# A 64-row matmul pass padded to 128 rows, and ScalarE's chunk loop of the convolution part written out

### What is the reference?

```python
t = einsum('bchw,oc->bohw', gn(x), w_in)              # 384 -> 384
tf = rfft2(patches_8x8(t)) * fft_filter               # per channel
t = conv_depthwise_3x3(irfft2(tf), w_dw)              # 384 channels
x1, x2 = t[:, :192], t[:, 192:]
g = gelu(x1) * x2                                     # 192 channels
x = x + einsum('bchw,oc->bohw', g, w_out)             # 192 -> 384
```

### What was edited?

The last pass of `out_block` multiplied rows 0 to 63 of `wout_lo[:, 1]` with the same rows of `g_half`. It now takes all 128 rows. Rows 64 to 127 of `wout_lo[:, 1]` are set to zero once, at the start, so that the low part of `g_half` in those rows adds nothing. ScalarE's steps of part C are all written out, with no inner loop; the image loop around them stays. `steps` returns ahead of its loop when there is nothing left to do.

```diff
@@ steps(eng, total, lo, hi, body)
             for c in range(lo):
                 body(c, c // 2, c, c % 2)
+            if lo >= hi:
+                return
             with eng.Fori(0, (hi - lo) // 2) as k:
@@ scalar engine, end of part C
-                steps(act, NCH + 2, 2, NCH - 2, part_c)
+                steps(act, NCH + 2, NCH + 2, NCH + 2, part_c)
@@ vector engine, start
-            split(wout_hi[:, :, :], wout_lo[:, :, :], wout_raw, 1.0)
+            link(split(wout_hi[:, :, :], wout_lo[:, :, :], wout_raw, 1.0))
+            nc.vector.tensor_scalar(wout_lo[HD:P, 1], wout_hi[HD:P, 1].bitcast(fp32), 0.0, None, ALU.mult)
@@ tensor engine, out_block
-                    nc.tensor.matmul(dst, wout_lo[0:HD, 1, cols], g_half[0:HD, :], start=False, stop=True).then_inc(s_out, 1)
+                    nc.tensor.matmul(dst, wout_lo[:, 1, cols], g_half[:, :], start=False, stop=True).then_inc(s_out, 1)
```

### What did one profiled run look like?

One profiled execution on the slowest core, in us unless ns is written; L12 is line 12 of the kernel. 1 busy time (PEld: TensorE's weight loads), 2 busy tenths in 40 slices (PEclk: granted clock), 3 DMA queues, 4 the chain that ended last, 5 costly groups with the idle time before them and its releaser, 6 DMA issues.

```text
span 4023.0 us, 61664 instructions
## 1 busy us (share of the span) xinstructions
PE 3573.4 (89%) x17808; PEld 3015.2 (75%) x17808; DVE 3182.7 (79%) x4878; ACT 1667.3 (41%) x2805; POOL 1796.2 (45%) x1114
## 2 busy tenths in 40 slices
PE   5988989889898898988989789897899979899798
PEld 5976769767796677966779666896668957699676
DVE  7976869768697686976879768797687976888777
ACT  2323634246342463425634255332553316533164
POOL 2553535435354343543435534454344544344443
PEclk9999989899899998999989999899998989999899
DMA  5213322133212332123321233213322132221322
GB/s 198 67 59 126 118 73 70 63 118 118 87 55 73 117 116 81 55 86 118 110 72 63 93 104 109 88 47 110 105 100 80 47 125 95 94 80 55 126 94 94
DMA packets 186273, 371.18 MB, mean 92 GB/s; under 512 B 7946, under 2 KB 9010, under 8 KB 185778
## 3 DMA queue, kind: packets, MB, share of 16 engines
q1 hardware_dynamic: 186034, 368.26, 26.6%
HBM read 267.56 MB, written 100.66 MB: 92 GB/s over the span
## 4 chain that ended last, share of the span: by engine, by line
PE 33%; issue 32%; POOL 18%; DVE 11%; ACT 3%; DMA 1%; POOLq 1%; DVEq 0%; ACTq 0%; SPq 0%
POOL t L443 9%; POOL x_lo L436 6%; PE bank L1231 5%; PE bank L1204 4%; PE bank L1197 4%; PE bank L1072 3%; PE bank L1073 3%; PE bank L1077 3%; POOL qn L480 3%; DVE bank L939 2%; DVE nrm L847 2%; DVE qt_lo L862 2%; DVE bn_x L908 2%; PE bank L1060 1%; PE bank L1151 1%
## 5 line engine op out<-in xcount | busy, mean ns | idle before, releaser
L443 POOL TENSOR_TENSOR t<-t 128x768 f32<-128x768 f32 x256 | 535.8, 2093 | 732.4 <-DVE t L783 732.4
L1073 PE MATMUL bank<-w_lo,x_hi 128*128 128x384 f32 x2322 | 795.8, 343 | 27.8 <-issue 27.8
L1072 PE MATMUL bank<-w_hi,x_hi 128*128 128x384 f32 x2322 | 793.8, 342 | 4.0 <-ACT x_hi L535 4.0
L939 DVE SCALAR_TENSOR_TENSOR bank<-big,wdw,bank 128x512 f32<-128x512 f32 x960 | 686.0, 751 | 107.8 <-PE bank L1231 104.2
L436 POOL TENSOR_TENSOR x_lo<-xa,x_hi 128x512 fp32r<-128x512 f32 x363 | 495.8, 1381 | 605.4 <-ACT x_hi L535 605.4
L504 POOL TENSOR_TENSOR prod<-prod 128x512 f32<-128x512 f32 x320 | 409.4, 1279 | 536.3 <-ACT prod L627 526.3
L540 ACT ACTIVATE t<-t 128x768 f32<-128x768 f32 x256 | 217.6, 850 | 931.5 <-POOL t L443 931.5
L1077 PE MATMUL bank<-w_hi,x_lo 128*128 128x384 f32 x2322 | 542.2, 342 | 0.5 <-POOL x_lo L436 0.5
L793 DVE SCALAR_TENSOR_TENSOR kt<-t 128x384 f32<-128x384 f32 x256 | 534.6, 2088 | 0.0
L1073 PEld LDWEIGHTS bank<-w_lo,x_hi 128*128 128x128 f32 x2322 | 444.0, 191 | 31.2 <-issue 31.2
L1072 PEld LDWEIGHTS bank<-w_hi,x_hi 128*128 128x128 f32 x2322 | 445.6, 192 | 4.4 <-ACT x_hi L535 4.4
(11 more groups left out here) (127 smaller groups left out, 6985.5 us busy)
## 6 DMA issues: line engine op xcount, KB each, us to landing
xr<-x SPq DMA_DIRECT2D x128, 768.0 KB, 4.7
xa<-x SPq DMA_DIRECT2D x66, 768.0 KB, 5.9
x_scratch<-xr SPq DMA_DIRECT2D x64, 768.0 KB, 3.5
xa<-x_scratch SPq DMA_DIRECT2D x64, 768.0 KB, 5.8
xr<-x_scratch SPq DMA_DIRECT2D x64, 768.0 KB, 4.8
out<-xr SPq DMA_DIRECT2D x64, 768.0 KB, 3.5
big<-x SPq DMA_DIRECT2D x8, 768.0 KB, 10.2
w_raw<-wqkv_t SPq DMA_DIRECT2D x1, 1728.0 KB, 7.1
```

The costliest lines, as they stand in the source:

```text
L443: nc.gpsimd.tensor_tensor(a, a, b[:, :, ::-1, :], ALU.add).then_inc(s_add, 1)
L939: nc.vector.scalar_tensor_tensor(dst, src, wdw[:, k, q:q + 1], so_far, ALU.mult, ALU.add)\
L1072: nc.tensor.matmul(dst, hi(k), whi(k), start=first and k == 0, stop=False)
L1073: nc.tensor.matmul(dst, hi(k), wlo(k), start=False, stop=False)
```

### How long did it take before?

| what | value |
|---|---|
| median of 3 runs | 4021.28 us (4017.39 to 4025.55) |
| the profiled execution | 4024.81 us, span 4023.0 us |
| TensorE (PE), matmuls | 3573.4 us busy, 89% |
| VectorE (DVE) | 3182.7 us, 79% |
| ScalarE (ACT) | 1667.3 us, 41% |
| GpSimd (POOL) | 1796.2 us, 45% |
| 900 to 920 us, in part C: PE, DVE, ACT, POOL busy | 19.96, 17.77, 14.14, 10.19 of 20 us |
| L1218, L1219, L1220: mean of one matmul record | 423, 425, 534 ns, 192 of each |
| ACT_TABLE_LOAD at L627 and at L604 | 16 each, 1283 ns each |

### Did it help?

The edit saved 1.6% of the run time.

The changed kernel takes 3959.89 us (median of 4 runs, 3957.17 to 3961.15) against 4022.99 us before (4017.39 to 4025.55, runs of the same comparison): a ratio of 0.9844, 95% interval 0.9827 to 0.9861, or 63.1 us less. The prediction was 3957 us, range 3938 to 3980.

The account below looks back on a forecast made before the run. TensorE was taken to pace the convolution part until VectorE's 17.8 us per chunk binds. 8 x (7.4 + 0.5 - 0.6 + 1.6) = 71 us, cut to 64 for new waits, gave 3957 us, range 3938 to 3980.

Parts of the forecast that it names:

- the switch of rows costs about 0.4 us: Convolution part, TensorE: going to the 64-row projection pass and back costs about 0.41 us, which 128 rows remove.
- a plain step would gain three such switches, 1.23 us: Chunk steps 2 to 7, TensorE busy throughout: 18 passes save 0.41 us each, 7.4 us per image.
- new waits on VectorE and ScalarE: Whole sum: some of the 71 us turns into waits for VectorE's filter products and ScalarE's copies, leaving 64.
- the loop's table load costs 1.6 us per image beyond the passes' saving: ScalarE's loop: 0.9 us once per image and about 1.2 at the first loop step, 0.4 already counted in the passes.
- Step 2, the first of the loop: First loop step, no projection giving TensorE other work: writing out the load saves about 1.2 us.
- the loop's entry brings the loads: ScalarE's loop begins each pass with a 1.28 us table load ahead of three products; written out, it is not needed.
- The forecast for the passes: Padded projection passes, per image: 7.4 us in steps 2 to 7, plus 0.5 in the last two, minus 0.6 before.
- that for the loop: ScalarE's steps written out without table loads: 1.6 us per image beyond the passes' saving.

### Why was the prediction right, and where its steps were not?

The total was right within 3 us (3957 forecast, 3959.9 measured), but that is partly luck: two of its terms were wrong in opposite directions. In what follows part C is the convolution part of an image with its steps 0 to 9, and a plain step is one in which the kernel before had no table load.

**That the switch of rows costs about 0.4 us: right.** The reasoning was that a 64-row pass among 128-row passes delays its own start and the start of what follows, and that padding removes this at no cost in columns. The stretch of four starts around the pass fell from 1.27 to 0.88 us, and the padded pass takes the 0.23 us of the others.

**That a plain step would gain three such switches, 1.23 us: wrong, it gained 0.39.** This is the step that failed. The prediction took TensorE, busy for 19.96 of 20 us, as the only limit and thought VectorE, at 17.8, far enough away; of its 71 us it set 7 aside for new waits on VectorE and ScalarE. But the order of waits, not the busy time, sets the limit: VectorE must have added a finished block to the image (the residual) before the projection's next block can enter the one output bank. The starts of TensorE's instructions in step 5 of the second image show it, padding against no padding and ScalarE's steps written out in both: the three switches shed 1.2 us, and 0.27 is given back ahead of the second group of filter passes, 0.40 at the second block, which waits for the residual of the first, and 0.20 at the third; with 0.06 more saved in smaller pieces, 20.17 us become 19.78. With half the rows of three filter products left out, 0.8 us less for VectorE per step, the loss at the second block was gone: a plain step of the changed kernel fell by 0.56 us, to 19.20, and the kernel by 31.0. In the kernel before, the same cut shortened a plain step by 0.17 us, and the kernel by 2.4. VectorE's turn took over as the limit when TensorE got faster.

**That the loop's table load costs 1.6 us per image beyond the passes' saving: too small.** With the steps written out alone and the 64-row pass kept, the kernel took 3996.4 us, 26.2 less than before: 3.3 us per image, where the prediction had 2.0 to 2.1 for this part alone. Step 4 lost 1.0 us, close to the 0.9 that the prediction read from the two step lengths, though not by the load ahead of the products alone: the loop has a load ahead of the gelu too, and TensorE's filter passes wait for that gelu. With copies as long as the first load in its place step 4 grew by only 0.3 us over straight code, with such copies at both places by 0.66. Step 2, the first of the loop, is the term that was mis-sized: it lost 2.7 us where 1.2 was forecast. What was missed there is the granted clock. The windows at the start of step 2 (us, busy time of PE, PEld, DVE, ACT and POOL, granted clock, DMA share, GB/s), in the kernel before, image 0 first and then image 1:

```profile
386.08:396.08 10.00, 7.71 (x35) 5.59 (x34) 8.76 (x14) 8.89 (x14) 4.35 (x5) 1.00 0.24 79
...
882.21:892.21 10.00, 7.87 (x30) 6.24 (x29) 8.09 (x12) 8.80 (x14) 4.35 (x5) 0.83 0.25 79
...
889.00:891.00 2.00, 2.00 (x6) 1.53 (x5) 1.81 (x4) 1.91 (x5) 0.50 (x1) 0.50 0.00 0
```

and the changed kernel:

```profile
867.75:877.75 10.00, 9.12 (x44) 7.00 (x44) 9.55 (x15) 8.13 (x14) 5.75 (x6) 1.00 0.25 79
```

The idle time of TensorE just ahead of it, in the kernel before and in the changed one:

```profile
886.88 0.91 PE L1197 MATMUL bank<-tb,t_mats 128*128 128x384 f32 x2 [2.13 <-ACT tb L591]
```

```profile
872.43 0.91 PE L1200 MATMUL bank<-tb,t_mats 128*128 128x384 f32 x2 [0.73 <-ACT tb L593]
```

With the load in front, TensorE stands still for 2.13 us, and in seven of eight images the clock is granted at 0.50, the lower of its two levels (1.2 against 2.4 GHz), soon after, which makes the step 1.2 us longer; in image 0 it stays at 1.00. Without the load it stands still for 0.73 us, and the clock did not fall there in any of 8 images, nor in the 8 of the kernel with only the steps written out. With copies of 1.26 us put in place of the load, the idle time is 1.97 us, step 2 was 1.25 us longer than without them, and the drop, with 1.2 us more, came in 2 of 8 images. So in these runs the drop came only behind the long idle time, and not every time.

**That the loop's entry brings the loads: right.** Of 32 loads 24 are gone. The Trainium skill ("ScalarE activation tables: per-element evaluation and per-set limits", "Table sets in the compiler and the runtime") says that loads are placed block by block; the trace agrees, with two loads in each of two loop passes per image before, and one per image, ahead of the first gelu, in straight code. A load took 1283 ns here, as on the page "ScalarE: Activation LUTs" ("What ACT_TABLE_LOAD costs") of the Trainium skill; of the further drain of about 1.38 us that this section names nothing is seen: the product follows 1.30 us after the load's start, and ScalarE's idle time ahead of the load is 1.03 us, as ahead of a step's first product without a load in the same loop.

**That nothing outside part C would move: not considered, and worth about a seventh of the gain.** Means of seven images: part C up to its last gelu went from 167.2 to 160.6 us, part A from 203.9 to 200.8, and part B with the stretch to the first product of part C from 117.0 to 119.0. That is 1.1 of the 7.6 us by which an image became shorter. The work in parts A and B is the same. In the windows at the start of part A the granted clock differs, in the kernel before:

```profile
1039.94:1049.94 10.00, 10.00 (x27) 6.33 (x26) 2.78 (x5) 3.23 (x4) 1.81 (x1) 0.58 0.10 40
...
1059.94:1069.94 10.00, 9.33 (x43) 9.34 (x44) 5.04 (x7) 0.81 (x2) 2.92 (x2) 0.72 0.01 2
```

and in the changed kernel, at the same places of the program:

```profile
1020.34:1030.34 10.00, 10.00 (x42) 8.84 (x41) 3.87 (x8) 3.94 (x6) 1.83 (x1) 0.76 0.30 96
...
1040.34:1050.34 10.00, 10.00 (x56) 10.00 (x55) 7.12 (x11) 1.96 (x3) 3.64 (x2) 0.91 0.01 2
```

TensorE is at 0.58 and 0.72 of its clock before, and at 0.76 and 0.91 after (0.77 and 0.75 in the 10 us between). In the 10 us ahead of part A it was busy for 1.7 us before and 1.5 after. From the end of part C into part A it ran at the lower of its two levels for 26.8 us per image before and 19.5 after. With the padding alone it was 19.0 us, and part A took 200.8 us; with the steps written out alone it was 22.9, and part A took 202.6. At the end of part A, and again at the end of part B, the low stretches grew, from 17.6 to 20.0 and from 13.7 to 16.6 us, and part B with the stretch behind it grew by 2.0 us. So these times go with the clock; why the low stretches changed is not shown, and no run isolated it.

**The cause, then.** The padding alone is worth 38.6 us (3984.05 against 4022.6 us): it removes a switch of about 0.4 us at 192 passes, of which VectorE's turn at the one output bank gives back more than half. Writing ScalarE's steps out is worth 26.2 us (3996.4 us): it removes three table loads per image, one in step 2 and two in step 4, that TensorE had to wait for, and with the first of them a drop of the clock in seven of eight images; and ScalarE's first instruction of a step starts about 0.1 us sooner than in the loop. The forecast for the passes (7.3 us per image, 58 in all) was too large by about 20 us, and that for the loop (16 to 17 us in all) too small by about 10; the first error was trimmed by the 7 us that the prediction took off its sum for new waits.

### What carries over to other kernels?

Read the start-to-start distances of TensorE around a pass with fewer rows: among full passes it can cost more than its columns, and zero rows cost nothing. Before counting such a saving in full, take the next releaser in the same step (here the residual that frees a single bank) and ask how much earlier it could come; an engine that is busy for 17.8 of 20 us has no slack of 2.2 us if its instructions stand in a fixed order between those of the first. A loop body whose engine needs two function tables may load them again in each pass: look for table loads at the first instruction of the body and price them where TensorE has nothing else to do.

### What was not expected of the hardware?

In step 2 an idle time of TensorE of 2.13 us was followed by the lower clock in 7 of 8 images of the kernel before and in 5 of 8 with the padding alone, and one of 1.97 us, with copies in place of the load, in 2 of 8 and 4 of 8; one of 0.73 us was in none of 16. Each such drop made the step about 1.2 us longer. And a change in part C moved part A, whose instructions were the same, by 3.1 us: the stretches at the lower clock around its start went from 26.8 to 19.5 us per image.
